# A chain of linear attention, softmax attention and experts on eight cores: new issue orders, the last batch's sums split over three engines, other warming products

**Profile.** One profiled execution on the slowest core, in us unless ns is written; L12 is line 12 of the kernel. 1 busy time (PEld: TensorE's weight loads), 2 busy tenths in 40 slices (PEclk: granted clock), 3 DMA queues, 4 the chain that ended last, 5 costly groups with the idle time before them and its releaser, 6 DMA issues.

```text
span 123.8 us, 2774 instructions; the slowest of 8 cores (121.2 to 123.9 us)
## 1 busy us (share of the span) xinstructions
PE 106.2 (86%) x855; PEld 80.6 (65%) x855; DVE 95.8 (77%) x399; ACT 69.8 (56%) x178; POOL 69.3 (56%) x79
## 2 busy tenths in 40 slices
PE   4997998698879999999999999999999988989000
PEld 1347577575448776786876889778789886649000
DVE  4355997069999798799879998786857768988981
ACT  4041451523137879596865626888789866663060
POOL 7999109993037317999730507796388926244000
PEclk9999999869999999999999999999999999999975
DMA  3989906415200053000531000000000001001002
GB/s 66 247 235 298 303 36 157 108 34 148 75 8 4 22 142 101 1 8 3 145 86 29 5 3 3 3 0 5 3 3 3 5 0 42 0 0 45 0 0 85
DMA packets 6032, 7.61 MB, mean 61 GB/s; under 512 B 657, under 2 KB 4865, under 8 KB 6018
## 3 DMA queue, kind: packets, MB, share of 16 engines
q1 hardware_dynamic: 5730, 7.18, 21.3%
q10 hardware_dynamic: 288, 0.26, 0.9%
HBM read 3.66 MB, written 0.52 MB: 34 GB/s over the span
## 4 chain that ended last, share of the span: by engine, by line
PE 40%; DVE 24%; ACT 9%; issue 6%; SPq 6%; POOL 5%; DMA 3%; ACTq 3%; DVEq 0%; POOLq 0%
SPq L441 5%; DVE bank L1474 4%; PE bank L514 4%; PE bank L818 3%; PE bank L717 3%; PE bank L582 3%; DVE mx L1486 3%; DVE x_in L1587 3%; ACTq L1085 3%; PE bank L546 3%; ACT shared L1185 2%; PE bank L723 2%; PE bank L680 2%; PE bank L638 2%; ACT u_lin L1193 2%
## 5 line engine op out<-in xcount | busy, mean ns | idle before, releaser
L1133 ACT ACTIVATE shared<-bank 128x512 f32<-128x512 f32 x48 | 27.0, 593 | 8.9 <-PE bank L717 6.3
L1880 POOL TENSOR_SCALAR_AFFINE_SELECT shared<-shared 128x1024 f32<-128x1024 f32 x16 | 17.4, 1090 | 17.1 <-ACT shared L1133 17.1
L1474 DVE CUSTOM_DVE_ANT_0 bank<-bank,pack 128x256 f32<-128x256 f32 x64 | 25.5, 448 | 1.6 <-PE bank L680 1.6
L818 PE MATMUL bank<-w_hl,x_hl 128*128 128x256 f32 x96 | 15.7, 281 | 0.0
L680 PE MATMUL bank<-k_st,q_st 128*128 128x512 f32 x32 | 14.1, 446 | 0.7 <-DVE mx L1474 0.7
L717 PE MATMUL bank<-q_st,k_st 128*128 128x256 f32 x64 | 13.7, 308 | 0.2 <-DMA q_st<-m_r 0.2
L818 PEld LDWEIGHTS bank<-w_hl,x_hl 128*128 128x128 f32 x96 | 13.6, 189 | 0.0
L1486 DVE TENSOR_REDUCE mx<-bank 128x4 f32<-128x512 f32 x16 | 11.0, 686 | 2.4 <-PE bank L677 2.4
L1049 ACT ACTIVATE ve<-mv,eps_t 128x2 f32<-128x2 f32 x16 | 4.6, 289 | 13.0 <-DVE mv L1408 12.8
L742 PE MATMUL bank<-shared,v_aug 128*32 128x256 f32 x128 | 10.6, 391 | 0.3 <-POOL shared L1880 0.3
L717 PEld LDWEIGHTS bank<-q_st,k_st 128*128 128x128 f32 x64 | 9.8, 189 | 1.6 <-issue 1.0
(11 more groups left out here) (151 smaller groups left out, 243.1 us busy)
## 6 DMA issues: line engine op xcount, KB each, us to landing
q_st<-hl SPq DMA_DIRECT2D x12, 128.0 KB
k_st<-hl SPq DMA_DIRECT2D x20, 64.0 KB
pack<-params SPq DMA_DIRECT2D x1, 588.0 KB, 10.7
pack<-params SPq DMA_DIRECT2D x1, 513.0 KB, 7.9
x_in<-x SPq DMA_DIRECT2D x2, 256.0 KB, 7.6
pack<-params SPq DMA_DIRECT2D x1, 512.0 KB, 11.4
out<-u_lin SPq DMA_DIRECT2D x4, 128.0 KB, 1.8
pack<-params SPq DMA_DIRECT2D x1, 449.0 KB, 9.2
```

The source lines that it names most:

```text
L818: last = mm(dst, x1_hl[b % 2][:, part, t * P:(t + 1) * P], w_hl[:, w_part, cols], start=False, stop=(part, w_part) == (0, 1))
L1133: run(dst, src, ACT.Exp, scale=SCALE)._wait_ge(b_ready.sem, b_ready.at(s, slot + 1)).then_inc(b_used.sem, 1)
L1474: return vec.tensor_tensor_reduce(scores, scores, cut["above"][:, T - cols:T], 1.0, LOWEST, ALU.add, ALU.max, dst)
L1880: gp.affine_select(out=blocks, in_=blocks, compare_op=ALU.is_ge, fill=0.0, base=0, pattern=[[0, 2 * G], [1, P]], channel_multiplier=-1)._w ...
```

**Old kernel.**

| | before |
|---|---|
| median of 3 runs | 125.59 us (125.21 to 125.8) |
| the profiled execution | 125.54 us, span 123.8 us on its slowest core |
| spans of the cores | 121.2 to 123.9 us |
| TensorE busy | 106.2 us (86%) |
| VectorE busy | 95.8 us (77%) |
| ScalarE busy | 69.8 us (56%) |
| GpSimd busy | 69.3 us (56%) |

**Task.**

```python
q, k, v = phi(x @ W_q), phi(x @ W_k), x @ W_v               # 64 wide; causal linear attention
x = layernorm(x + (causal(q k^T) v / max(q . cumsum(k), 1e-6)) @ W_o)
# the block of attention and experts
q = k_in = rope(x)                                          # 16 heads of 8
attn = softmax(causal(q Wq^T (k_in Wk^T)^T / sqrt(8)))
x1 = layernorm(x + (attn @ (x Wv^T)) @ out_proj^T + b, ln1)
gates = softmax(x1 @ gate_w^T + gate_b); top two of 8 experts
moe = sum over the two of gate * (x1 @ expert_w[e]^T + expert_b[e])
y = layernorm(x1 + moe, ln2)
out = layernorm(x + y)
```

**Patch.**

- `warm_up` has nine fillers instead of eight and goes first; the fillers read `ones_b`, now 128 rows, and `part_b`, a new tile of 1/128 that GpSimd sets first. The product that puts a one into the linear attention's banks sums 128 rows of ones and 1/128 instead of one row. Other fillers are added or taken away; five (`fill_front`) stand before the first scores.
- `weighted` takes two groups of heads in one call, one call behind the other.
- `experts` waits only for the high part of its input at first and takes the product of the low part last.
- For the last batch, ScalarE scales the odd pairs of experts, TensorE adds them by the identity into two banks (`last_gated_sum`), and VectorE adds these to its own four sums (`total`).
- The order of calls changes on every engine and on the two DMA queues: for example the second pair's keys product, its copy, and its first output come earlier.

The diff, cut; the rest is more of the same reordering of calls.

```diff
-WARM = 8
+WARM = 9
...
-        ones_b = sb("ones_b", [1, T], BF16)
+        ones_b = sb("ones_b", [P, P], BF16)
+        part_b = sb("part_b", [P, T], BF16)
...
             shift_rows(0)
+            shift_rows(1)
+            shift_rows(2)
             query_rows(0)
             key_rows(0, 0)
-            shift_rows(1)
             query_rows(1)
             key_rows(1, 0)
             key_rows(1, 1)
+            expert_bias()
             maxima_rows(0, 0)
-            shift_rows(2)
             maxima_rows(0, 1)
-            expert_bias()
             query_rows(2)
             key_rows(2, 0)
             key_rows(2, 1)
...
 
-            fill_b = ones_r[:, :].bitcast(BF16)
+            def filler(bank_):
+
+                mm(bank_.rearrange("p (n x) -> p n x", n=2), ones_b[:, :], part_b[:, :].unsqueeze(1).to_broadcast([P, 2, T]),
+                   start=True, stop=True)
 
             def fill(n):
 
                 for _ in range(n):
-                    mm(PV[:, :], fill_b[:, 0:P], fill_b[:, :], start=True, stop=True)
+                    filler(PV[:, :])
 
             def warm_up():
-                pe.wait_ge(consts_set.sem, consts_set.at(0))
+                pe.wait_ge(one_set.sem, one_set.at(0))
+                pe.wait_ge(part_set.sem, part_set.at(0))
                 fill(WARM)
+
+            def fill_front(n):
+
+                pe.wait_ge(den_max.sem, den_max.at(0))
+                for _ in range(n):
+                    filler(SA[0][:, :])
 
             def fill_late(n):
 
...
                 for _ in range(n):
-                    mm(MA[:, :], fill_b[:, 0:P], fill_b[:, :], start=True, stop=True)
+                    filler(MA[:, :])
...
             def ones(j):
 
-                if j == 0:
-                    pe.wait_ge(one_set.sem, one_set.at(0))
                 for bank_ in LIN[j][0:2]:
-                    mm(bank_[:, 0:T], ones_b[:, 0:P], ones_b[:, 0:T], start=True, stop=False)
+                    mm(bank_[:, 0:T], ones_b[:, :], part_b[:, :], start=True, stop=False)
 
             def lin_projections(j):
 
@@ -726,26 +737,27 @@
                             last._wait_ge(b_used.sem, used)
                 last.then_inc(b_ready.sem, 1)
 
-            def weighted(b, c):
-
-                col = (c % 2) * T
-                if c >= 2:
-                    pe.wait_ge(pv_copied.sem, pv_copied.at(b, 1))
-                elif b > 0:
-                    pe.wait_ge(ctx_ready.sem, ctx_ready.at(b - 1, 1))
-                if c == 0:
-                    pe.wait_ge(v_stored.sem, v_stored.at(b))
-                    if b == 0:
-                        pe.wait_ge(b_out_ready.sem, b_out_ready.at(0))
-                for g in range(G):
-                    h, rows = G * c + g, slice(VW * g, VW * (g + 1))
-                    first = mm(PV[rows, col:col + T], v_aug[b % 3][:, 0, h, :], probs[c % 2][:, 0:3:2, g, :],
-                       start=True, stop=False)
-                    if g == 0:
-                        first._wait_ge(masked.sem, masked.at(b, c + 1))
-                    last = mm(PV[rows, col + P:col + T], v_aug[b % 3][:, 1, h, :], probs[c % 2][:, 1, g, :],
-                              start=False, stop=True)
-                last.then_inc(pv_ready.sem, 1)
+            def weighted(b, *groups):
+
+                for c in groups:
+                    col = (c % 2) * T
+                    if c == 2:
+                        pe.wait_ge(pv_copied.sem, pv_copied.at(b, 1))
+                    elif c == 0 and b > 0:
+                        pe.wait_ge(ctx_ready.sem, ctx_ready.at(b - 1, 1))
+                    if c == 0:
+                        pe.wait_ge(v_stored.sem, v_stored.at(b))
+                        if b == 0:
+                            pe.wait_ge(b_out_ready.sem, b_out_ready.at(0))
+                    for g in range(G):
+                        h, rows = G * c + g, slice(VW * g, VW * (g + 1))
+                        first = mm(PV[rows, col:col + T], v_aug[b % 3][:, 0, h, :], probs[c % 2][:, 0:3:2, g, :],
+                                   start=True, stop=False)
+                        if g == 0:
+                            first._wait_ge(masked.sem, masked.at(b, c + 1))
+                        last = mm(PV[rows, col + P:col + T], v_aug[b % 3][:, 1, h, :], probs[c % 2][:, 1, g, :],
+                                  start=False, stop=True)
+                    last.then_inc(pv_ready.sem, 1)
 
             def by_token(b, t):
 
...
 
+            def last_gated_sum(n):
+
+                if n == 0:
+                    pe.wait_ge(lg_ready.sem, lg_ready.at(LAST - 1))
+                for t in range(NT):
+                    for i in range(2):
+                        last = mm((MC, PV)[t][:, 0:D], ident, gated[:, 2 * n + i, t, :],
+                                  start=(n, i) == (0, 0), stop=(n, i) == (1, 1))
+                        if t == 0 and i == 0:
+                            last._wait_ge(gated_ready.sem, gated_ready.at(LAST, n + 1))
+                if n == 1:
+                    last.then_inc(last_sum_ready.sem, 1)
+
             def experts(b, ep):
 
                 if ep == 0:
-                    pe.wait_ge(x1_lo_ready.sem, x1_lo_ready.at(b))
+                    pe.wait_ge(x1_hi_ready.sem, x1_hi_ready.at(b))
                 if b == 0 and ep == 0:
                     pe.wait_ge(w_lo_set.sem, w_lo_set.at(0))
                     pe.wait_ge(bias_lo_set.sem, bias_lo_set.at(0))
 
                 last_b, last_ep = expert_bank_user(b, ep)
-                if last_b is not None and (last_b == LAST or last_ep % 2 == 0):
+                if last_b is not None and last_ep % 2 == 0:
                     for t in range(NT):
-                        pe.wait_ge(acc_ready[t].sem,
-                                   acc_ready[t].at(last_b, 2 * last_ep + 2 if last_b == LAST else last_ep + 2))
+                        pe.wait_ge(acc_ready[t].sem, acc_ready[t].at(last_b, last_ep + 2))
                 elif last_b is not None:
                     pe.wait_ge(gated_ready.sem, gated_ready.at(last_b, last_ep // 2 + 1))
                 if b == 0 and ep == 0:
...
                 for t in range(NT):
                     dst, cols = expert_bank(b, ep)[:, t * EW:(t + 1) * EW], slice(ep * EW, (ep + 1) * EW)
                     mm(dst, ones_r[:, 0:P], eb_st[:, cols], start=True, stop=False)
-                    for part, w_part in ((0, 0), (1, 0), (0, 1)):
+                    for part, w_part in ((0, 0), (0, 1), (1, 0)):
                         last = mm(dst, x1_hl[b % 2][:, part, t * P:(t + 1) * P], w_hl[:, w_part, cols],
-                                  start=False, stop=(part, w_part) == (0, 1))
+                                  start=False, stop=part == 1)
+                        if ep == 0 and t == 0 and part == 1:
+                            last._wait_ge(x1_lo_ready.sem, x1_lo_ready.at(b))
                 last.then_inc(ex_ready.sem, 1)
 
+            warm_up()
             ones(0)
-            warm_up()
             lin_projections(0)
-            ones(1)
-            fill(1)
+            fill(2)
             lin_keys(0)
             lin_scores(0)
             lin_denominators(0)
             lin_output(0, 0)
+            ones(1)
             lin_output(0, 1)
             lin_projections(1)
-            fill(3)
+            fill(2)
             inputs(0)
-            fill(2)
+            lin_keys(1)
             first_queries_keys()
             values(0)
             lin_scores(1)
-            lin_keys(1)
+            value_bias_turned()
             lin_denominators(1)
+            lin_output(1, 0)
             inputs(1)
-            lin_output(1, 0)
+            lin_output(1, 1)
             queries_keys(1)
-            lin_output(1, 1)
-            fill(2)
+            fill_front(5)
             a_unit(0, 0, 0)
             a_unit(0, 0, 1)
-            values(1)
             a_unit(0, 0, 2)
             a_unit(0, 1, 0)
-            value_bias_turned()
             a_unit(0, 1, 1)
             a_unit(0, 1, 2)
+            values(1)
             a_unit(0, 2, 0)
             a_unit(0, 2, 1)
             maxima_turned(0, 0)
             a_unit(0, 2, 2)
+            value_bias_out()
             a_unit(0, 3, 0)
-            value_bias_out()
             a_unit(0, 3, 1)
             a_unit(0, 3, 2)
             a_unit(1, 0, 0)
+            a_unit(1, 0, 1)
             b_unit(0, 0, 0)
             b_unit(0, 0, 1)
+            a_unit(1, 0, 2)
...
             weighted(3, 3)
-            experts(2, 0)
+            fill_tail(3)
             by_token(3, 0)
             by_token(3, 1)
+            experts(2, 0)
+            context_turned(3)
             experts(2, 1)
-            context_turned(3)
-            fill_tail(2)
             output(3)
             experts(2, 2)
             experts(2, 3)
+            fill_tail(4)
+            x1_turned(3)
             fill_tail(2)
-            x1_turned(3)
-            fill_tail(3)
             logits(3)
-            fill_tail(7)
```

(239 more changed lines are left out.)

95 lines of the change are left out of this document (42 added, 53 removed).

**Forecast.** The prediction took TensorE to bound the kernel from 34 us on. Gains of 1.3 us at the front, 0.9 in the tail and 0.2 in the middle summed to 2.4, from 125.6 to 123.2 us, range 121.6 to 125.3.

**Outcome.** Faster: a run takes 2.6% less time than it did.

| | before | after |
|---|---|---|
| median | 125.5 us (125.21 to 125.8, 4 runs) | 122.27 us (122.23 to 122.31, 4 runs) |
| ratio | | 0.974, 95% interval 0.9718 to 0.9762 |
| spans of the cores, profiled execution | 121.2 to 123.9 us, mean 122.62 | 118.9 to 120.7 us, mean 119.79 |
| slowest core above the mean | 1.28 us | 0.91 us |

What follows compares the result with a forecast made beforehand.

Steps and rivals of the forecast that it cites:

- the middle: From 34 us on, where TensorE is busy: joined weighted sums and the new order were to gain 0.2 us.
- the front: The stretch where TensorE starves, with a low clock from 22 to 28 us: a gain of 1.3 us was forecast.
- the end: The tail, where TensorE is idle: shared sums and statistics leaving the chain were together to gain 0.9 us.
- TensorE bounds the kernel from 34 us on: Middle: TensorE busy for 15.63 of 16.00 us at full clock, so reordering wins back only a few tenths.
- 1.4 for the clock: Front, 22 to 28 us: 4.98 us of TensorE work would take about 3.6 at full clock, 1.4 less.
- 0.7 for the wait: Front: of TensorE's 1.11 us wait for ScalarE's copy of the keys product, perhaps 0.7 goes.
- 1.1 for fillers: Front: five fillers before the first scores cost about 1.1 us if they aren't hidden.
- 3.9 us of shared sums for 4.26: Tail: VectorE's sixteen weighted adds, 4.26 us, become 3.9 when shared with ScalarE and TensorE.
- 0.5 for statistics that leave the chain: Tail: the third batch's statistics leave the end of the chain, where four took 0.87 us; gain 0.5.
- four products by the identity: Tail: TensorE's products after ScalarE's copies, about 1.0 us, since two such products took 0.61.
- The strongest way to a slower time: Middle: one reordered wait stalls in-order engines by 3 us, giving 126.4 us; chance of slower 0.10.

**Why the prediction was right in the total and wrong in the shares.**

The change makes the kernel 3.2 us faster, 125.5 to 122.27 us. **The main cause is the new order of the calls between the first scores and the last gate, the middle, in which TensorE has the least slack: with the front and the end of the new kernel but the old order between them, it took 124.37 us, 2.1 us more.** About half of that is that two groups of weighted sums now stand side by side: with five such pairs parted again, each first group one unit earlier, which held up nobody, it took 123.28 us, 1.0 us more (by the ratios to the kernel before, 1.8). On TensorE the parting costs 0.32 us for each pair in changes between narrow and full products.

The forecast was 123.2 us, a gain of 2.4: 1.3 at the front, 0.2 in the middle, 0.9 at the end. On the mean of the cores the front gave 0.1 at most, the middle 2.1 and the end 0.6, and 0.4 more came from the slowest core. That the total lay so near is in part luck: the front was put more than 1 us too high, and the middle 1.9 too low.

- *TensorE bounds the kernel from 34 us on.* This held, and it was read too narrowly. It was busy for 15.63 of 16.00 us between 50 and 66 us, and the prediction took the missing 0.37 as a sign that an order could win back only tenths. It put the middle at 0.2 us; it gave 2.1. That is the step that failed. Part of what counted as busy was the time between products of different width. A narrow product (128 rows by 32 columns) starts 0.21 us after a full one, where full ones follow each other after 0.12; a full one starts 0.20 us after a narrow one, where the next narrow group would start after 0.07; and the full product behind it comes 0.22 us later, not 0.12. Joining two groups removes one change to full products and one back, 0.32 us. With five pairs parted, TensorE's busy time in the stretch of the exponentials was 58.09 us for 56.47 on one core, with as many instructions. The Trainium skill, TensorEngine Tiling (Array Packing), section Key Properties, says that a change of the tiling mode drains TensorE. The trace agrees in direction: a group of sixteen narrow products followed by a full product took 0.81 us, followed by another narrow one 0.67.

- *The front gives 1.3 us, because the clock is low there and TensorE waits for ScalarE.* The waits and the clock were read rightly on one core, and both went away, but the time did not follow. (The terms, 1.4 for the clock and 0.7 for the wait less 1.1 for fillers, make 1.0, so the 1.3 took the fillers for partly hidden.) The low clock stood on two of the eight cores of that execution; the other six had full clock between 22 and 30 us, and the first exponentials start at 34.9 us on the mean both before and after. Behind the wait for ScalarE stood another: the first score product waits 1.01 us for the DMA of the key rows even after five fillers of 1.24 us, since that transfer lasts from 22.07 to 26.35 us; seven of the eight cores wait for it. With the old order in the middle the front's gain at the last exponential was 0.1 us. What the front is good for is the slowest core. On the mean of the executions that the ratios use it ended 1.2 to 1.6 us above the mean of the cores in the kernel before, 0.7 after, 0.9 with the old order in the middle, and 1.3 with the new kernel's five front fillers left out.

- *The fillers cost about 1.1 us if they are not hidden.* They are hidden, in the wait for the DMA. Without them TensorE stood for 2.12 us there, its granted clock fell to a mean of 0.57 to 0.73 of 2.4 GHz on seven of eight cores, so at 1.2 GHz for more than half of those 4 us, and the kernel took 123.26 us, 1.0 more by the medians (the intervals of the ratios overlap).

- *The end gives 0.9 us: 3.9 us of shared sums for 4.26, and 0.5 for statistics that leave the chain.* The mechanism was right and the second term too large. From the gate to the last statistics it is 4.27 us after (110.15 to 114.42) and was 4.61 (112.56 to 117.17): 0.34, as forecast. The forecast counted four products by the identity; the change has eight, which take 2.19 us, but all save 1.2 us of that passes beside ScalarE's copies, near the 1.0 that was put down. From those statistics to the next multiplication by the norm's weight it is 0.87 for 1.13: 0.26, not 0.5. Over eight cores the part behind the gate fell from 11.2 to 10.6 us, and with the old end put back it was 11.2 again: 0.6 us. By the medians the old end costs 0.4 us, with overlapping intervals.

- *Experts begun on the high part* do not show in the end. In the trace the product of the low part waits 0.45 us for GpSimd (107.44), but the gate comes at 110.15, and neither ScalarE nor VectorE then waits for a product. No run took this part away alone; the kernel with the old order in the middle has it too, and its last gate is only 0.1 us earlier than before's.

- *The strongest way to a slower time was one reordered call that holds up an engine.* It did not happen in the change, but it is real: parting the pairs by moving the second group later made ScalarE's copy wait 7.6 us instead of 2.4 and gave a ratio of 1.0133 to the kernel before; joining the pairs in the old order, by moving the first groups later, gave 1.028. The joining pays only with an order made for it.

- What stays open: the other half of the middle's 2.1 us. The marks place it in part: with the old order the way from the last exponential to the last gate is 0.7 us longer, and TensorE's idle time among the exponentials is 2.1 us on the mean for 1.4. It lies in the order of some hundred calls on five engines, and no run tells single moves apart.

**What to carry to other kernels.**

Look at the starts of neighbouring instructions, not at the busy share, when an engine seems full: a group of narrow products between full ones can hide 0.3 us that the profile counts as work. Read a low clock on all cores before it is priced, and look for the next wait behind the one that the change removes, here a DMA behind ScalarE. When a call is moved to join another, ask first who waits for it: the same joining was worth 1.0 us in one order and cost 3.7 us in another.

**What the runs showed of the hardware.**

- Narrow (128 by 32) and full products one after the other cost TensorE time in which no wait is shown: 0.09 us at the first narrow product, 0.13 at the first full one and 0.10 at the one behind it, together 0.32 us for a narrow group that stands apart. Five such groups made TensorE's busy time 1.6 us longer and the kernel 1.0 us slower.
- The granted clock at one place differs between the cores of one execution: 0.69 and 0.70 from 22 to 26 us on two cores of the kernel before, 1.00 on the other six, with the same instructions. The kernel's time is that of the slowest core, so a fall on two of eight cores is seen in it.
- What TensorE did ahead of the first scores bears on its clock there: idle for 2.12 us it had a mean of 0.57 from 26 to 30 us on one core, and 0.57 to 0.73 on seven of eight; with five products of 128x512 in that gap it had 1.00 on all eight, and those products made no score product later on the cores that waited for a DMA anyway.
